# A macaron transformer block: where the softmax maxima, the projections and the mask are computed

## The edit

- The maxima in slots of the first FFN go from 67 to 96, which are all of the first four groups; two of the slots use one PSUM bank alone. The second FFN of blocks 0 and 1 takes 148 maxima instead of 127, and 16 maxima of the second half are placed in the last steps of the first.
- Key buffers go from six to seven; a load into the extra one is issued before the attention.
- The q, k, v projection of the last block is spread over steps 4 to 14 instead of 3 to 7.
- The output projection of blocks 0 and 2, and the norm behind it, are cut into planes and halves that go through one PSUM bank between the scores.
- A masked maximum of the first attention stage, and of those 16, gets its mask from TensorE (identity times mask, added in PSUM), and VectorE then reduces it plainly. Elsewhere VectorE still adds the mask.

```diff
-KSLOTS = 6
+KSLOTS = 7
...
-            EARLY_SLOTS = {(2, 0): 4, (2, 1): 4, (2, 2): 2, (2, 3): 2, (2, 4): 2, (2, 13): 6, (2, 14): 6, (2, 15): 6,
-                           (3, 0): 4, (3, 1): 4, (3, 2): 3, (3, 3): 2, (3, 4): 2,
-                           (3, 11): 4, (3, 12): 4, (3, 13): 4, (3, 14): 4, (3, 15): 4}
+            EARLY_SLOTS = {(2, 0): 6, (2, 1): 6, (2, 2): 4, (2, 3): 2, (2, 4): 2, (2, 13): 6, (2, 14): 6, (2, 15): 6,
+                           (3, 0): 5, (3, 1): 5, (3, 2): 4, (3, 3): 4, (3, 4): 4, (3, 9): 3, (3, 10): 3,
+                           (3, 11): 6, (3, 12): 6, (3, 13): 6, (3, 14): 6, (3, 15): 6}
+            EARLY_PLACES = {(3, 9): (0, 1, 2), (3, 10): (1, 1, 1)}
...
-            MID_SLOTS = {(0, 4): 5, (0, 5): 4, (0, 6): 5, (0, 7): 4, (0, 8): 5}
-            MID_SLOTS |= {(0, q): 5 for q in range(11, NQ)} | {(1, q): 4 if q == 2 else 5 for q in range(NQ)}
-            MID_TURNS = {(1, 3): NG_H}
+            MID_SLOTS = {(0, q): 5 for q in range(4, 9)} | {(0, q): 6 for q in range(11, NQ)} | {(1, q): 6 for q in range(NQ)}
+            MID_SLOTS |= {(0, 15): 5, (1, 2): 5, (1, 10): 5}
+            MID_TURNS = {(0, 15): NG_H, (1, 10): NG_H + 1}
...
-                if d < 8:
-                    return (0, 0, 0, 0, 2, 5, 8, 12)[d]
-                return 12 + (d - 7) * (N_HALF - N_EARLY - 12) // 29
+                if d < 15:
+                    return max(0, 2 * (d - 6))
+                if d < 38:
+                    return 16 + (d - 14) * (N_HALF - N_EARLY - 16) // 23
+                return N_HALF - N_EARLY + (d - 37) * AHEAD // 9
...
-            LAST_UNITS = {(4, 1): 0, (5, 0): 1, (6, 0): 2, (6, 2): 3}
+            LAST_UNITS = {(6, 1): 0, (8, 1): 1, (10, 1): 2, (11, 2): 3}
...
-            HEADS_STEP, SUM_STEP, TURN_STEP = {39: 0, 148: 2}, {42: 0, 151: 2}, {46: 0, 156: 2}
+            NEXT = 113
+            HEADS_AT = {(35, 0): (0, 0), (36, 0): (0, 1)}
+            SUMS_AT = {(37, 1): (0, 0), (38, 1): (0, 1)}
+            TURNS_AT = {(43, 0): (0, 0), (44, 0): (0, 1)}
...
+                                for k in range(0, P, 32) if masked_by_product(n) else ():
+                                    last = nc.tensor.matmul(psum[k:k + 32, max_bank(n), cols - P:cols], identb[:, k:k + 32],
+                                                            mask[:, BT - P:BT], start=False, stop=True, skip_group_check=True)
...
-            TAILS = (max(a for a in max_at if a < SPLIT) + 1, max(max_at) + 1)
+            TAILS = (SPLIT, max(max_at) + 1)
...
-                            if c < qt:
-                                nc.vector.tensor_reduce(to, psum[:, bank, :], AX.X, ALU.max).then_inc(s["max_read"], 1)
+                            if c < qt or masked_by_product(n):
+                                cols = BT if c < qt else P * (i + 1)
+                                nc.vector.tensor_reduce(to, psum[:, bank, 0:cols], AX.X, ALU.max).then_inc(s["max_read"], 1)
```

More of the change, by code:

```diff
@@ L85, in as_f32, with norm_stats @@
             return ap.bitcast(F32)
-        def norm_stats(b):
-            for i in range(SUB):
+        def norm_stats(b, tiles=range(SUB)):
+            for i in tiles:
                 t = b * SUB + i
@@ L96, in build_program, with inverse_root @@
         ROOT_OPS = 11
+        ROOT_PARTS = 4
         MAGIC = float(0x5F3759DF)
-        def inverse_root(dve, s, use, b):
+        def inverse_root(dve, s, use, b, parts=range(ROOT_PARTS)):
             tiles = slice(b * SUB, (b + 1) * SUB)
@@ L103, in inverse_root @@
             n = ROOT_OPS * use
[L104 to L108, removed]
+            for part in parts:
+                if part == 0:
+                    nc.vector.tensor_scalar(t.bitcast(I32), v.bitcast(I32), 1, None, ALU.logical_shift_right).then_inc(s["newton"], 1)
+                    nc.vector.tensor_scalar(half, v, -0.5, None, ALU.mult).then_inc(s["newton"], 1)
+                    dve.wait_ge(s["newton"], n + 2)
+                    nc.vector.tensor_scalar(y.bitcast(I32), t.bitcast(I32), -1.0, MAGIC, ALU.mult, ALU.add).then_inc(s["newton"], 1)
+                    continue
+                step = part - 1
                 dve.wait_ge(s["newton"], n + 3 * step + 3)
@@ L150, in unit_bank @@
             def unit_bank(n):
[L152 removed]
+                return 0 if n >= NU * (NB - 1) else 4 + (n % NU == 3 and n < 2 * NU)
             def row_bank(n):
[L155 removed]
+                return 0 if n >= SUB * (NB - 1) else 5
             groups = [(0, 0), (0, 1), (1, 0), (1, 1), (0, 2), (0, 3), (1, 2), (1, 3)]
@@ L224, in slot_work @@
                     for q in range(NQ):
[L225 to L230, removed]
+                        n = slots.get((b, q), 0)
+                        mine = [(first + k, len(work) + k) for k in range(n)]
+                        counts = places.get((b, q), (min(n, 2), min(max(n - 2, 0), 2), max(n - 4, 0)))
+                        cuts = (0, counts[0], counts[0] + counts[1], n)
+                        work += [("max", e) for e, _ in mine]
+                        first += n
+                        at[b, q] = [[u for _, u in mine[a:z]] for a, z in zip(cuts, cuts[1:])]
                         if (b, q) in turns:
@@ L234, in slot_work, with slot_bank, slot_before @@
                 return work, at
-            early, early_at = slot_work(EARLY_SLOTS, EARLY_TURNS, 0)
-            mid, mid_at = slot_work(MID_SLOTS, MID_TURNS, N_HALF)
+            early, early_at = slot_work(EARLY_SLOTS, EARLY_PLACES, EARLY_TURNS, 0)
+            mid, mid_at = slot_work(MID_SLOTS, {}, MID_TURNS, MID0)
             early_place = {u: n for n, u in enumerate(early)}
             mid_place = {u: n for n, u in enumerate(mid)}
-            BRIDGE = {(4, 0): 2, (5, 0): 1, (5, 1): 1, (5, 3): 1, (6, 0): 1, (6, 1): 1, (6, 3): 1}
-            N_BRIDGE = sum(BRIDGE.values())
-            LATE = N_HALF + N_MID
-            def quota(d):
-                if d < 8:
-                    return (0, 0, 0, 0, 2, 5, 8, 12)[d]
-                return 12 + (d - 7) * (N_HALF - N_EARLY - 12) // 29
+            one_bank = [u for at in EARLY_PLACES for k in range(3) for u in early_at[at][k]]
+            def slot_bank(work, u):
+                return 5 if work is early and u in one_bank else 4 + u % 2
+            def slot_before(work, u):
+                return max((e for e in range(u) if slot_bank(work, e) == slot_bank(work, u)), default=None)
+            N_BRIDGE = 12
+            LATE = MID0 + N_MID
+            def quota(d):
+                if d < 15:
[3 more added lines that the diff above has]
+                return N_HALF - N_EARLY + (d - 37) * AHEAD // 9
             def late_quota(d):
-                whole, first = NHQ * len(chunks) - LATE, 2 * 32 - (N_MID - 112)
-                return (d - 49) * first // 16 if d < 66 else first + (d - 65) * (whole - first) // 72
+                return (d - SPLIT + 1) * (NHQ * len(chunks) - LATE) // 92
             def max_steps():
@@ L268, in max_steps @@
                     r = key_load(g, c)
-                    ready = [keys_free(r) + 2] if r >= 4 else []
-                    ready += [queries_free(g) + 2] if g >= QSLOTS else []
-                    at.append(max([d, at[-1]] + ready))
+                    ready = [free + 2 for free in (keys_free(r), queries_free(g)) if free and not free <= SPLIT <= d]
+                    d = max([d, at[-1]] + ready)
+                    at.append(d + 1 if at[-STEP_MAX:] == [d] * STEP_MAX else d)
                 return at
@@ L276, in program @@
             max_end = [max_at[NHQ * ends[g] + NHQ - 1] for g in range(NG_A)]
-            turn_at = [{-2: 1, -1: SPLIT + 1}.get(max_end[g], max_end[g] + 2) for g in range(NG_A)]
+            turn_at = [{-2: g - 1, -1: SPLIT + 1}.get(max_end[g], max_end[g] + 2) for g in range(NG_A)]
             for g in EARLY_TURNS.values():
@@ L302, in ended @@
                 return steps[d][0] if steps[d + 1][0] != steps[d][0] else None
+            FIRST_GATHERS = {13: 0, 14: 1}
             def gathered(d):
-                if d == 7:
-                    return 0
-                return ended(d - 2) if d > 7 else None
+                if d in FIRST_GATHERS:
+                    return FIRST_GATHERS[d]
+                return ended(d - 2) if d > begin[2] + 2 else None
+            WEIGHT_AT = (27, 1)
+            NEXT = 113
+            HEADS_AT = {(35, 0): (0, 0), (36, 0): (0, 1)}
+            SUMS_AT = {(37, 1): (0, 0), (38, 1): (0, 1)}
+            TURNS_AT = {(43, 0): (0, 0), (44, 0): (0, 1)}
+            HEADS_SPLIT = {(35, 2): (0, 0), (36, 2): (0, 1)}
+            SUMS_JOINED = {(38, 0): (0, 0), (39, 0): (0, 1)}
+            STATS_AT = {(39, 1): (0, (0, 1)), (39, 2): (0, (2, 3))}
+            ROOTS_AT = {(40, j): (0, j) for j in range(ROOT_PARTS)}
+            NORMED_AT = {(41, 0): (0, 0), (41, 1): (0, 1), (41, 3): (0, 2), (42, 0): (0, 3)}
+            TURNS_SPLIT = {(43, 2): (0, 0), (44, 2): (0, 1)}
```

(135 more changed lines are left out.)

303 lines of the change are left out of this document (125 added, 178 removed).

## What the kernel has to compute

```python
x = x + 0.5 * ffn(layernorm(x))
x = x + attn(layernorm(x))          # softmax(q k^T / 4, causal) v, then Wo, bo
x = x + 0.5 * ffn(layernorm(x))
# ffn(z) = (gelu(z Wg^T) * (z Wu^T)) Wd^T
```

## Where the time went without the edit

| | us |
|---|---|
| median time | 1063.77 |
| the profiled execution, time | 1067.03 |
| the profiled execution, span | 1065.3 |
| PE busy | 1017.7 (96%) |
| PEld busy | 702.5 (66%) |
| DVE busy | 696.6 (65%) |
| ACT busy | 553.5 (52%) |
| POOL busy | 97.2 (9%) |

### Its profile

How to read it: one execution, slowest core, us unless ns; L and a number is a source line. 1 busy time by engine, 2 the same in 40 slices (tenths; PEclk the granted TensorE clock), 3 DMA queues, 4 the chain that set the end, 5 groups by cost and what they waited for, 6 DMA issues and landing times.

```text
span 1065.3 us, 23388 instructions
## 1 busy us (share of the span) xinstructions
PE 1017.7 (96%) x9514; PEld 702.5 (66%) x9514; DVE 696.6 (65%) x1605; ACT 553.5 (52%) x1008; POOL 97.2 (9%) x337
## 2 busy tenths in 40 slices
PE   5999999999999788989999999999999999999998
PEld 4888888887887444348877774344444434588887
DVE  7986545557547668845778875879889861443333
ACT  6754442442443667763322226877887877633232
POOL 0000000000001326320000000111011111100000
PEclk9999999999999989999999999999999999999999
DMA  7010043043031453121000000111120100000000
GB/s 205 2 28 8 7 133 71 7 133 71 1 87 52 105 142 85 48 68 35 1 1 21 1 1 22 36 43 37 43 72 3 42 3 2 2 1 1 20 1 20
DMA packets 85181, 44.18 MB, mean 41 GB/s; under 512 B 47954, under 2 KB 85074, under 8 KB 85074
## 3 DMA queue, kind: packets, MB, share of 16 engines
q1 hardware_dynamic: 85074, 42.69, 15.3%
HBM read 25.63 MB, written 16.78 MB: 40 GB/s over the span
## 4 chain that ended last, share of the span: by engine, by line
PE 83%; DVE 7%; ACT 3%; issue 2%; DMA 2%; POOL 1%; SPq 0%; ACTq 0%; POOLq 0%; DVEq 0%
PE psum L1016 17%; PE psum L763 15%; PE psum L857 10%; PE psum L946 9%; PE psum L1035 8%; PE psum L778 8%; PE psum L885 6%; PE psum L881 3%; DVE attn_part_max L1553 2%; PE psum L810 2%; ACT attn_prob L1344 2%; PE psum L991 1%; PE psum L822 1%; PE psum L123 1%; PE psum L958 1%
## 5 line engine op out<-in xcount | busy, mean ns | idle before, releaser
L1339 ACT ACTIVATE attn_prob<-psum 128x512 f32<-128x512 f32 (+3 forms) x508 | 237.0, 545 | 79.9 <-PE psum L857 78.1
L1553 DVE TENSOR_REDUCE attn_part_max<-psum 128x1 f32<-128x512 f32 x384 | 241.5, 684 | 36.7 <-PE psum L885 18.6
L763 PE MATMUL psum<-ffn_xt,all_w_hi 128*128 128x512 f32 x512 | 167.8, 409 | 0.0
L946 PE MATMUL psum<-attn_prob,attn_vals 128*32 128x512 f32 (+3 forms) x1280 | 148.8, 539 | 6.7 <-POOL attn_prob L677 6.2
L1556 DVE CUSTOM_DVE_ANT_0 attn_junk<-psum,attn_mask 128x128 bf16<-128x128 f32 (+3 forms) x256 | 116.0, 488 | 48.1 <-PE psum L885 31.1
L1380 ACT ACTIVATE ffn_act_out<-psum 128x512 f32<-128x512 f32 x64 | 38.3, 598 | 144.8 <-PE psum L1016 144.1
L1035 PE MATMUL psum<-all_w_hi,ffn_inner 128*128 128x256 f32 x512 | 103.8, 287 | 0.2
L763 PEld LDWEIGHTS psum<-ffn_xt,all_w_hi 128*128 128x128 f32 x512 | 91.8, 190 | 17.2
L778 PE MATMUL psum<-all_w_hi,ffn_inner 128*128 128x256 f32 x512 | 101.5, 282 | 0.3 <-DVE all_x L1504 0.2
L763 PE MATMUL psum<-ffn_xt,all_w_lo 128*128 128x512 f32 x256 | 101.6, 397 | 0.0
L677 POOL TENSOR_SCALAR_AFFINE_SELECT attn_prob<-attn_prob 128x128 f32<-128x128 f32 x256 | 71.8, 298 | 241.2 <-ACT attn_prob L1339 180.3
(11 more groups left out here) (162 smaller groups left out, 1657.3 us busy)
## 6 DMA issues: line engine op xcount, KB each, us to landing
qk_rows<-qkv_parts SPq DMA_DIRECT2D x16, 384.0 KB, 2.6
qk_rows<-qkv_parts SPq DMA_DIRECT2D x16, 256.0 KB, 3.0
attn_k_early<-qk_rows SPq DMA_DIRECT2D x9, 384.0 KB, 3.6
attn_q_early<-qk_rows SPq DMA_DIRECT2D x8, 384.0 KB, 3.9
attn_vals<-v_rows SPq DMA_DIRECT2D x48, 64.0 KB, 3.8
attn_q_more<-qk_rows SPq DMA_DIRECT2D x8, 384.0 KB, 3.6
attn_k_more<-qk_rows SPq DMA_DIRECT2D x8, 384.0 KB, 4.6
attn_k_late<-qk_rows SPq DMA_DIRECT2D x7, 384.0 KB, 3.5
```

The source lines that it names most:

```text
L763: last = nc.tensor.matmul(psum[:, 2 * m + q % 2, :], w_part[a][:, 3 * g + m, pl, o:o + P], xt[:, b % 2, c, pl, :], start=(n == 0), stop=(n ...
L946: last = nc.tensor.matmul(psum[32 * hd:32 * hd + 32, O0, at:BT], vals[:, key_slot(r) * SUB + kb % SUB, VALUES_AT[hd]:VALUES_AT[hd] + 32], ...
L1339: nc.scalar.activation(prob[:, n % PRING, at:BT], psum[:, score_bank(n), at:BT], ACT.Exp).then_inc(s["exp"], 1)
L1553: nc.vector.tensor_reduce(to, psum[:, bank, :], AX.X, ALU.max).then_inc(s["max_read"], 1)
```

## A guess before measuring

TensorE was taken to set the time nearly everywhere, with room only in the first attention stage. 11.8 - 8.7 - 3 + 2 - 9 - 3 = -9.9 us gave 1054 us, range 1043 to 1064.

## On the chip

The edit cost 2.6% of the run time.

The changed kernel takes 1091.82 us, the median of 4 runs (1088.01 to 1092.3), against 1064.14 us: a ratio of 1.0255 (95% interval 1.0229 to 1.028), or 27.7 us slower. The span of the profiled execution grows from 1065.3 to 1090.4 us.

What follows compares the result with a forecast made beforehand.

Steps and rivals of the forecast that it cites:

- the moved maxima: First two FFN parts: 96 maxima instead of 67 and 148 instead of 127, 50 more, +11.8 us on TensorE's path.
- one later stretch of 25 us: Second attention stage: TensorE has 0.2 us free in 25, with VectorE close behind.
- the wait of group 4 for its queries: First attention stage's start: group 4's maxima no longer wait right behind it for queries, 6.77 us of the chain.
- the forecast gain of 8.7 us for 37 maxima: Second attention stage: loses 37 of 321 maxima, worth -8.7 us, as TensorE and VectorE are both almost full.
- the gain of 10 us and more: First attention stage: 13 fewer maxima in number, -3 us, and 9 us of idle time expected back.
- The output projection in pieces: Output projection cut into pieces in both halves: 3 us expected back.
- The mask on TensorE: 64 masks cost TensorE some 4 us, half hidden, +2 in the sum; the plain reduction alone gains almost nothing.
- The strongest way to slower: FFN slots: VectorE fills 5.5 us and binds, while the first attention stage keeps its gaps: 1068 us; chance of slower 0.11.

## Afterwards

### Why the prediction was wrong

The forecast was 1054 us, 10 us faster; the kernel became 27.7 us slower.

By stages, the first two FFNs took 17.9 us more, where the forecast put 11.8 for the moved maxima; the second attention stage 1.4 us more, where it put 8.7 less; the first attention stage 5.7 us more, where it put 10 us and more less.

**The main cause: maxima stand too close behind the loads of their keys.** A maximum is placed two steps behind the step that frees its key buffer. TensorE stood still four times, 9.4 us in all, until such a load was complete, and its granted clock fell to half behind two of these waits. With the distance raised from two steps to four and nothing else changed, the kernel took 1077.7 us instead of 1091.8: 14.1 of the 27.7 us. The prediction put waits for key loads at nothing. The distance was two steps before the change as well; what is new is how often the maxima reach it. Before, it happened once, at step 66, and the product with the values behind that wait ran at half speed there too:

```profile
691.55 2.00 issue
694.62 1.71 PE psum L946 x8
```

The prediction took the second attention stage from one later stretch of 25 us, with 0.2 us free; this wait was not in it. The new waits have two sources. In the first attention stage the change itself moved a load: the keys of group 5 (groups counted from 0) were loaded at step 7 and wanted at step 16, and now they are loaded at step 13 and wanted at step 15. The prediction said that the wait of group 4 for its queries would go, which it did (3.3 us), and missed that group 5 would wait for keys in its place (2.5 us). The other three come from running ahead: with 148 maxima in the second FFN and 16 before it, the second attention stage has used up all loaded keys by step 62, does no maxima in steps 63 to 65, and then takes three key loads in a row as each buffer comes free. Of the 9.4 us, 6.5 passed after the keys had landed, in waiting for the values that are loaded with them and that a maximum does not read; what a wait for the keys alone would have saved was not tried.

**The second cause: 21 maxima moved into the second FFN bought nothing.** The prediction priced a maximum at 0.235 us of TensorE's time both in an FFN slot and in an attention step. In the slot that is right: two take 0.45 us in the chain of the changed kernel,

```profile
652.26 0.45 PE psum L938 x2
652.71 1.39 PE psum L1101 x6
```

and with waits the 21 cost that FFN 6.8 us. In the second attention stage the price depends on how many are left. From the product with the values of step 87 to that of step 138 no key is late, neither before nor with the distance of four: these steps took 126.3 us with the 189 maxima of before, 122.0 with 170 and 121.8 with 157. The first 19 fewer gave 0.22 us each (between two kernels that differ in more than that), the next 13 next to nothing. Over the whole stage, with key loads in time, 305 maxima gave 265.8 us (with a quota that ends two steps earlier) and 284 gave 267.3, where the 321 of before took 274.7; 3.5 us of that step from 321 to 305 lie in steps 64 to 67 (9.6 us instead of 13.0), where the kernel before had its own late load. Putting the 21 back into this stage, on top of the key distance, brought 8.9 us (1077.7 to 1068.8). So the forecast gain of 8.7 us for 37 maxima was the wrong step: only for about the first half of them does the price hold. The engine that it left out is ScalarE. Stretches of the changed kernel around the steps without maxima (PE, PEld, DVE, ACT, POOL busy):

```profile
705.70:707.90 2.20, 1.87 (x28) 0.58 (x24) 0.69 (x1) 1.81 (x4) 0.00 (x0) 1.00 0.00 0
707.90:710.10 2.20, 1.87 (x28) 0.58 (x24) 0.00 (x0) 2.03 (x5) 0.00 (x0) 1.00 0.00 0
```

A step without any maximum still takes 2.24 us, with TensorE free for 0.33 us and ScalarE busy 2.03 of 2.20; in a row of steps with three maxima each a step takes 2.46 (steps 50 to 55 of the kernel before), in a row with four 2.61 (steps 77 to 83 with the distance of four). So the first three cost about 0.07 us each, a third of their price; as I read these rows, below three the exponentials set the step, and a maximum removed only lets TensorE wait longer for them. An exponential of 512 columns takes 0.608 us (mean of 270 in the kernel before), and three in a row took 1.57:

```profile
707.56 1.57 ACT L1427 ACTIVATE attn_prob<-psum 128x512 f32<-128x512 f32 x3
```

The Trainium skill, "ScalarE: Activation LUTs", section "What ACT_TABLE_LOAD costs", gives 186 ns plus 0.833 ns per element for an activation with immediate scale and bias, and an overlap of 93 ns back to back: as an estimate 4 x (612 - 93) = 2.08 us for a step's four. The trace agrees on the single one (0.608 us) and has a little more overlap, (3 x 0.608 - 1.57) / 2 = 0.13 us; the four of this step took 2.06 us.

**The first FFN: right in direction, too cheap.** 29 more maxima were to cost 6.8 us; the stage grew by 10.2, about 6.5 us of products (29 x 0.225) and most of the rest in waits: TensorE's idle time there rose from 13.3 to 16.5 us. Whether the move earned its price is open. With both causes above taken away, moving the 29 back into steps 6 to 11, five a step, made the kernel 2.6 us slower (1068.8 to 1071.4): the attention stage grew by 14.2 us, about 5 of them by a lower clock, and the FFN gave 9.1. But the kernel before, with the 29 in its own places, has a first attention stage of 138.1 us, as long as the one without them.

**The first attention stage: the gain of 10 us and more did not come.** With key loads in time it takes 137.7 us, 138.1 before. Idle time was taken for time that fewer maxima would free: 9 us of it were to come back, but TensorE's idle time in the stage was 18.8 us before, 19.6 in the changed kernel, and still 17.4 with key loads in time. With these in time the first 16 steps did become shorter (48.4 us instead of 56.5 from product to product with the values), some 3.5 us of that by the clock (0.96 and 0.90 over two stretches of 25 us before, 1.00 in both now). But steps 16 to 46 took as much more, 85.8 instead of 77.9. Of this, 5.9 us lie in steps 16 to 35: they hold about as many maxima as before (76 and 78), but TensorE is busy there for 51.8 us instead of 46.3, with the masks and the first pieces of the output projection. The last eleven steps give the other 2.1 us; they now hold 20 maxima, 16 of them the second half's, and one exponential per head to the end, where before they had no maxima and took the exponentials in pairs. With the mask back on VectorE, TensorE was busy for 49.8 us in steps 16 to 35, and they became only 0.6 us shorter. What the pieces, the 16 maxima and the single exponentials weigh was not tried.

**Smaller steps.** The output projection in pieces was to bring 3 us: from step 143 to the end of the second attention stage it is 37.4 us before and 37.7 after, so nothing. The mask on TensorE was to cost 2 us: putting it back on VectorE in a kernel with no late key load gave 1070.3 against 1068.8 us, so it costs nothing that shows. The strongest way to slower that was named, VectorE filling the FFN slots, was not it: TensorE's idle time in the second FFN rose only from 0.1 to 2.0 us.

About 3.5 us (ratio 1.0037, interval 1.0025 to 1.005, against runs of before made beside it) remain when both causes are taken away: the first FFN's 10.0 us, against 8.9 us that the second attention stage then gains on before (274.7 to 265.8), with 0.9 us more in the second FFN.

### What to carry to other kernels

When work is moved ahead, ask what data it will then wait for: a distance between a load and its use that cost one wait before cost four as soon as the consumer caught up, and behind two of these TensorE paid again in clock. Ask too whether a wait counts loads that the waiting work does not read. Price a moved operation in the stage that it leaves by a step with and without it, not by its duration: here the price held for the first 19 maxima taken out and was gone for the next 13. Idle time in a stage is not room either, until a run has put something there.

### What the runs showed of the hardware

A wait of under 3 us cost TensorE more than itself. Behind the 2.86 us wait the clock was at half (1.2 instead of 2.4 GHz) while the engine was busy without a gap:

```profile
718.20:722.30 4.10, 4.10 (x48) 1.77 (x44) 1.64 (x9) 2.35 (x5) 0.00 (x0) 0.52 0.00 0
```

The length of the wait alone does not settle whether the clock falls. Behind waits of 2.04 and 2.05 us in the same stage (728.6 and 741.0 us) it stayed full, and so it did with the mask moved, where the three waits of this stage were 1.79, 1.52 and 1.67 us; but behind the wait of 2.00 us in the kernel before it fell to half (0.62 over 693.5 to 698.0 us). The Trainium skill, "TensorE: Matmul & The Clock Gate", section "What's actually happening", says that the gate is binary, and that one kernel measures differently from run to run with the gate's phase at its start. These runs agree as far as they go: the stretch above is near half, and five executions of one kernel (127 maxima in the second FFN, key distance two) had mean clocks of 0.992 to 0.997 and times of 1070.8 to 1076.8 us.
